# A decoder layer on eight cores: cross attention's first scores in two products instead of three, with interleaved heads and a new order

### Which function is being tuned?

```
q = query @ Wq + bq            # (112, 256): 16 heads of 16 channels
kvp = kv @ Wkv + bkv           # (375, 512)
k, v = split(kvp)
scores = einsum('bhqd,bhkd->bhqk', q, k) * scale + bias[None]   # bias = -slope_h * |distance|
attn = softmax(scores)
out = einsum('bhqk,bhkd->bqhd', attn, v) @ Wo + bo
```

### Which lines change?

Heads of a pair are interleaved: the even rows of a strip hold one head and the odd rows the other (weights, biases, masks and marker rows are permuted on the host to match). GpSimd writes the keys' rounded part twice (`k_pairs`, one copy per head of the pair) and their rest into a tile of its own (`k_rest`). Two copies per batch item then put the rest over the rows of the other head, and two more repeat the rounded query in the rows that were zero. So a product of the rounded query with a pair tile gives rounded by rounded and rounded by rest at once, and with the query's rest (still zero in the other head's rows) two products are left. Spreading keys into the strips takes 2 copies per item instead of 8. The step lists of all engines and the bank table are new.

```diff
-        k_parts = [split(f"k_parts{p}", [P, HALF, EVEN_KEYS]) for p in range(2)]
+        k_pairs = [sb(f"k_pairs{p}", [P, HALF, 2, EVEN_KEYS], F32R) for p in range(2)]
+        k_rest = sb("k_rest", [P, HALF, EVEN_KEYS], F32R)
...
                 for head in range(2):
-                    for r in range(STRIPS):
-                        row = STRIP * r + D * head
-                        sp.dma_start(k_strips[b % 2][row:row + D, :, head, 0:KEYS], k_x[row:row + D, :, 0:KEYS])\
-                            .then_inc(keys_spread, 16)
+                    sp.dma_start(k_strips[b % 2][head::2, :, head, 0:KEYS], k_x[head::2, :, 0:KEYS])\
+                        .then_inc(keys_spread, 16)
+
+            def pair_keys(b):
+
+                sp.wait_ge(s["kx_parts"], (b + 1) * HALF)
+                for head in range(2):
+                    sp.dma_start(k_pairs[b % 2][1 - head::2, :, head, :].bitcast(F32), k_rest[head::2, :, :].bitcast(F32))\
+                        .then_inc(keys_paired, 16)
+
+            def pair_queries(b):
+
+                sp.wait_ge(s["qx_parts"], b + 1)
+                for head in range(2):
+                    queries = q_parts[b % 2][0]
+                    sp.dma_start(queries[1 - head::2, head].bitcast(F32), queries[head::2, head].bitcast(F32))\
+                        .then_inc(queries_paired, 16)
...
             def scores_cross(b, j):
                 if j == 0:
-                    pe.wait_ge(s["qx_parts"], b + 1)
-                if j % 2 == 0:
-                    pe.wait_ge(s["kx_parts"], b * HALF + j // 2 + 1)
+                    pe.wait_ge(queries_paired, (b + 1) * 2 * 16)
+                    pe.wait_ge(keys_paired, (b + 1) * 2 * 16)
...
-                for a, c in ((1, 0), (0, 1), (0, 0)):
+                for a in (1, 0):
                     for r in range(STRIPS):
                         m, row, head = place(j, r)
                         mm = pe.matmul(dst[r][0:T, 0:EVEN_KEYS], q_parts[b % 2][a][row:row + STRIP, head, m, :],
-                                       k_parts[b % 2][c][row:row + STRIP, m, :], start=(a == 1), stop=(a + c == 0))
-                        if a + c == 0:
+                                       k_pairs[b % 2][row:row + STRIP, m, head, :], start=(a == 1), stop=(a == 0))
...
             def keys_parts(b, g):
                 pool.wait_ge(s["kx_sb"], b * HALF + g + 1)
                 since(pool, s["scores_x_mm"], (b - 1) * HEADS)
-                parts([t[:, g, :] for t in k_parts[b % 2]], k_x[:, g, :]).then_inc(s["kx_parts"], 1)
+                since(pool, keys_paired, b * 2 * 16)
+                keys = k_x[:, g, :]
+                nc.gpsimd.tensor_copy(k_pairs[b % 2][:, g], keys.unsqueeze(1).broadcast_to([P, 2, EVEN_KEYS]))\
+                    .then_inc(s["parts_hi"], 1)
+                n_parts[0] += 1
+                pool.wait_ge(s["parts_hi"], n_parts[0])
+                nc.gpsimd.tensor_tensor(k_rest[:, g, :], keys, k_pairs[b % 2][:, g, 0, :].bitcast(F32), ALU.subtract)\
+                    .then_inc(s["kx_parts"], 1)
```

More of the change, by code:

```diff
@@ L44 @@
 BANKS = {
[L45 to L54, removed]
[35 rows of a table removed]
@@ L90 @@
-    ("wo_s", 0): 7, ("wo_s", 1): 7, ("wo_s", 2): 2, ("wo_s", 3): 0, ("wo_x", 0): 7, ("wo_x", 1): 7, ("wo_x", 2): 5,
-    ("wo_x", 3): 6, ("x1T", 0): 5, ("x1T", 1): 0, ("x1T", 2): 0, ("x1T", 3): 6, ("x2T", 0): 0, ("x2T", 1): 5,
-    ("x2T", 2): 3, ("x2T", 3): 6,
+    ("atr_s", 0): 1, ("atr_s", 1): 1, ("atr_s", 2): 7, ("atr_s", 3): 6, ("atr_x", 0): 2, ("atr_x", 1): 5,
+    ("atr_x", 2): 7, ("atr_x", 3): 2, ("ks", 0): 2, ("ks", 1): 2, ("kx", 0, 0): 5, ("kx", 0, 1): 5,
+    ("kx", 1, 0): 3, ("kx", 1, 1): 6, ("kx", 2, 0): 6, ("kx", 2, 1): 4, ("kx", 3, 0): 1, ("kx", 3, 1): 3,
@@ new lines @@
+    ("lat", 0): 1, ("lat", 1): 0, ("logits", 0): 7, ("logits", 1): 6, ("logits", 2): 3, ("logits", 3): 2,
+    ("lows", 0, 0): 4, ("lows", 0, 1): 3, ("lows", 1, 0): 2, ("lows", 1, 1): 1, ("lows", 2, 0): 1,
+    ("lows", 2, 1): 1, ("lows", 3, 0): 2, ("lows", 3, 1): 4, ("moe", 0, 0): 6, ("moe", 0, 1): 0, ("moe", 0, 2): 3,
+    ("moe", 0, 3): 0, ("moe", 1, 0): 5, ("moe", 1, 1): 4, ("moe", 1, 2): 5, ("moe", 1, 3): 2, ("moe", 2, 0): 3,
+    ("moe", 2, 1): 4, ("moe", 2, 2): 5, ("moe", 2, 3): 0, ("moe", 3, 0): 5, ("moe", 3, 1): 3, ("moe", 3, 2): 4,
@@ L93 @@
+    ("moe", 3, 3): 1, ("moe", 3, 4): 2, ("ot", 0): 0, ("ot", 1): 5, ("ot", 2): 1, ("ot", 3): 6, ("otr_s", 0): 7,
+    ("otr_s", 1): 3, ("otr_s", 2): 6, ("otr_s", 3): 5, ("otr_x", 0): 0, ("otr_x", 1): 7, ("otr_x", 2): 0,
[35 rows of a table added]
+    ("wo_s", 0): 3, ("wo_s", 1): 2, ("wo_s", 2): 5, ("wo_s", 3): 4, ("wo_x", 0): 4, ("wo_x", 1): 5, ("wo_x", 2): 2,
+    ("wo_x", 3): 0, ("x1T", 0): 4, ("x1T", 1): 3, ("x1T", 2): 0, ("x1T", 3): 7, ("x2T", 0): 6, ("x2T", 1): 7,
+    ("x2T", 2): 1, ("x2T", 3): 6,
 }
@@ L230, in decoder_kernel @@
         keys_spread = sem("keys_spread")
+        keys_paired = sem("keys_paired")
+        queries_paired = sem("queries_paired")
         names = [
@@ L373, in _ @@
             for step, *at in (
[L374 to L378, removed]
+                (load_columns,), (load_queries,), (load_keys,), (load_xT, 1), (load_causal,), (load_kv,),
+                (load_ctx, 0), (load_rows,), (load_ctx, 1), (load_outs,), (load_x, 0), (load_cross,), (load_x, 1),
+                (load_x, 2), (spread_keys, 0), (pair_keys, 0), (load_alibi,), (load_ctx, 2), (load_x, 3),
+                (pair_queries, 0), (load_near,), (spread_keys, 1), (load_ctx, 3), (pair_keys, 1), (pair_queries, 1),
+                (stage_weights, 0), (pair_keys, 2), (spread_keys, 2), (stage_weights, 1), (pair_queries, 2),
+                (stage_weights, 2), (pair_keys, 3), (pair_queries, 3), (spread_keys, 3), (stage_weights, 3),
+                (store, 0), (store, 1), (store, 2), (store, 3),
             ):
@@ L578, in scores_cross @@
                         mm = pe.matmul(dst[r][0:T, 0:EVEN_KEYS], q_parts[b % 2][a][row:row + STRIP, head, m, :],
-                                       k_parts[b % 2][c][row:row + STRIP, m, :], start=(a == 1), stop=(a + c == 0))
-                        if a + c == 0:
+                                       k_pairs[b % 2][row:row + STRIP, m, head, :], start=(a == 1), stop=(a == 0))
+                        if a == 0:
                             mm.then_inc(s["scores_x_mm"], 1)
@@ L595, in scores_turned @@
                 if j == 0:
-                    pe.wait_ge(keys_spread, (b + 1) * 2 * STRIPS * 16)
+                    pe.wait_ge(keys_spread, (b + 1) * 2 * 16)
                 pe.wait_ge(s["q_strips_sb"], b * QUADS + j + 1)
@@ L696, in _ @@
-                (att_cross_turned, 1), (values_cross, 3, 0), (lows_turned, 2, 1), (weighted_cross, 2, 0),
-                (weighted_cross, 2, 1), (scores_turned, 2, 2), (out_cross, 1), (scores_turned, 2, 3),
-                (values_cross, 3, 1), (scores_cross, 3, 1), (experts_pair, 0, 0), (scores_cross, 3, 2),
-                (weighted_cross, 2, 2), (lows_turned, 3, 0), (weighted_cross, 2, 3), (scores_cross, 3, 3),
-                (experts_pair, 0, 1), (x2_turned, 1), (values_cross, 3, 2), (scores_turned, 3, 0),
@@ L706, in _ @@
-                (out_cross, 3), (experts_pair, 2, 0), (experts_pair, 2, 1), (experts_pair, 2, 2), (x2_turned, 3),
-                (experts_pair, 2, 3), (router, 3), (experts_pair, 3, 0), (experts_pair, 3, 1), (experts_pair, 3, 2),
-                (experts_pair, 3, 3),
+                (latent, 0), (queries_self, 0), (keys_self, 0), (latent, 1), (scores_self, 0), (queries_self, 1),
+                (values_self, 0), (scores_self, 1), (turned_self, 0, 0), (keys_cross, 0, 0), (values_cross, 0, 0),
@@ new lines, in _ @@
+                (turned_self, 0, 1), (turned_self, 0, 2), (keys_cross, 0, 1), (turned_self, 0, 3),
+                (values_cross, 0, 1), (weighted_self, 0), (turned_self, 1, 0), (values_self, 1), (keys_self, 1),
+                (out_self_turned, 0), (values_cross, 0, 2), (att_self_turned, 0), (scores_self, 2), (out_self, 0),
+                (values_cross, 1, 0), (turned_self, 1, 1), (turned_self, 1, 2), (keys_cross, 1, 0),
+                (turned_self, 1, 3), (keys_cross, 1, 1), (x1_turned, 0), (values_self, 2), (weighted_self, 1),
@@ new lines, in _ @@
+                (queries_cross, 0), (out_self_turned, 1), (turned_self, 2, 0), (turned_self, 2, 1), (scores_self, 3),
+                (turned_self, 2, 2), (att_self_turned, 1), (values_cross, 1, 1), (turned_self, 2, 3), (out_self, 1),
+                (weighted_self, 2), (turned_self, 3, 0), (out_self_turned, 2), (scores_cross, 0, 0), (values_self, 3),
+                (values_cross, 1, 2), (scores_cross, 0, 1), (x1_turned, 1), (att_self_turned, 2), (queries_cross, 1),
+                (scores_cross, 0, 2), (out_self, 2), (turned_self, 3, 1), (keys_cross, 2, 0), (turned_self, 3, 2),
@@ new lines, in _ @@
+                (lows_turned, 0, 0), (scores_cross, 0, 3), (scores_turned, 0, 0), (turned_self, 3, 3),
```

(161 more changed lines are left out.)

94 lines of the change are left out of this document (removed), and 70 rows, old and new, of the table BANKS.

### What does the profiler show before the change?

How to read it: one execution, slowest core, us unless ns; L and a number is a source line. 1 busy time by engine, 2 the same in 40 slices (tenths; PEclk the granted TensorE clock), 3 DMA queues, 4 the chain that set the end, 5 groups by cost and what they waited for, 6 DMA issues and landing times.

```text
span 142.1 us, 4825 instructions; the slowest of 8 cores (141.1 to 142.1 us)
## 1 busy us (share of the span) xinstructions
PE 130.8 (92%) x1750; PEld 101.4 (71%) x1750; DVE 101.9 (72%) x444; ACT 82.9 (58%) x218; POOL 85.5 (60%) x116
## 2 busy tenths in 40 slices
PE   6999999999999999899989989999999999999910
PEld 2698768789977687678767768876777777767800
DVE  1037973875679967967892597949966978898991
ACT  4036999999989474456649946685257553111100
POOL 8604199793994008979899996429984472061501
PEclk9999999999999999999999999999999999999997
DMA  3999942356430041023404036000000001010101
GB/s 99 212 305 309 282 146 79 72 144 178 94 74 13 5 114 40 5 44 69 148 2 150 15 63 164 28 0 5 2 5 0 5 0 35 5 32 0 35 0 32
DMA packets 5429, 10.69 MB, mean 75 GB/s; under 512 B 951, under 2 KB 3383, under 8 KB 5406
## 3 DMA queue, kind: packets, MB, share of 16 engines
q1 hardware_dynamic: 5262, 10.15, 25.6%
q10 hardware_dynamic: 144, 0.23, 0.7%
HBM read 8.38 MB, written 0.46 MB: 62 GB/s over the span
## 4 chain that ended last, share of the span: by engine, by line
PE 26%; POOL 10%; DVE 8%; issue 7%; ACT 2%; POOLq 0%; DVEq 0%; ACTq 0%
PE bank L419 9%; PE bank L603 5%; PE bank L620 4%; POOL probsT_x L1267 3%; PE bank L578 3%; POOL wexp_lo L1198 2%; PE bank L406 2%; PE bank L412 1%; DVE acc L1106 1%; POOL ctx_parts_lo L1247 1%; PE bank L400 1%; POOL k_parts_lo L1237 1%; DVE stats L993 1%; DVE lowered_x L1024 1%; POOL rstd L1204 1%
## 5 line engine op out<-in xcount | busy, mean ns | idle before, releaser
L1024 DVE CUSTOM_DVE_ANT_0 lowered_x<-bank,alibi_sb 112x375 f32<-112x375 f32 x64 | 31.5, 543 | 5.4 <-PE bank L578 5.1
L858 ACT ACTIVATE probsT_x<-bank 128x336 f32<-128x336 f32 x64 | 24.3, 456 | 9.3 <-PE bank L603 9.3
L1267 POOL TENSOR_TENSOR probsT_x<-probsT_x,near_sb 119x448 f32<-119x448 f32 x16 | 18.4, 1152 | 5.3 <-ACT probsT_x L858 5.3
L1204 POOL TENSOR_TENSOR rstd<-veps,minus_half 112x1 f32<-112x1 f32 x12 | 6.7, 561 | 21.0 <-DVE veps L997 21.0
L967 DVE CUSTOM_DVE_ANT_0 probs_s<-bank,square_sb 112x112 f32<-112x112 f32 x64 | 13.2, 269 | 5.1 <-PE bank L487 3.4
L603 PE MATMUL bank<-q_strips,k_strips 32*128 32x112 f32 x384 | 15.0, 284 | 0.6 <-DVE q_strips L1034 0.2
L603 PEld LDWEIGHTS bank<-q_strips,k_strips 32*128 32x128 f32 x384 | 12.4, 186 | 4.2 <-issue 2.9
L419 PE MATMUL bank<-wexp_hi,x2T_lo 128*112 128x512 f32 (+1 forms) x34 | 14.0, 411 | 0.0
L1229 POOL TENSOR_TENSOR probs_s<-probs_s,nmax_s 112x448 f32<-112x448 f32 x8 | 7.4, 936 | 10.6 <-DVE nmax_s L967 10.6
L419 PE MATMUL bank<-wexp_lo,x2T_hi 128*112 128x512 f32 (+1 forms) x34 | 12.9, 380 | 0.0
L620 PE MATMUL bank<-probsT_x,v_x 128*32 128x112 f32 (+1 forms) x384 | 12.4, 262 | 0.6 <-issue 0.4
(11 more groups left out here) (142 smaller groups left out, 342.8 us busy)
## 6 DMA issues: line engine op xcount, KB each, us to landing
w_stage<-in_w_staged_dram SPq DMA_DIRECT2D x4, 512.0 KB, 3.8
ctxT<-in_ctx_turned_dram SPq DMA_DIRECT2D x4, 376.0 KB, 6.5
k_strips<-k_x SPq DMA_DIRECT2D x32, 46.9 KB, 2.1
near_sb<-in_near_dram SPq DMA_DIRECT2D x1, 833.0 KB
xwkv<-in_w_kv_dram SPq DMA_DIRECT2D x1, 512.0 KB, 9.2
rows_sb<-in_rows_dram SPq DMA_DIRECT2D x1, 512.0 KB, 9.4
w_cross_sb<-in_w_cross_dram SPq DMA_DIRECT2D x1, 512.0 KB, 10.8
x_in<-in_x_dram SPq DMA_DIRECT2D x4, 112.0 KB, 10.0
```

What stands on the lines that cost most here:

```text
L858: nc.scalar.activation(probsT_x[quad % 3][:, :, r * T:(r + 1) * T], held["st", b, j, r][:, 0:NC * T].rearrange("p (c t) -> p c t", t=T), A ...
L1024: nc.vector.tensor_tensor_reduce(out=lowered_x[n % 3][:], in0=held["sx", b, j, r][0:T, 0:KEYS], in1=alibi_sb[:, m, :], scale=-1.0, scalar= ...
L1267: nc.gpsimd.tensor_tensor(probs, probs, near_sb[:, STRIPS * j:STRIPS * (j + 1), :] .rearrange("p h t -> p (h t)"), ALU.mult).then_inc(s["n ...
```

### How fast was the old version?

| | before |
|---|---|
| median of 3 runs | 144.15 us (144.05 to 144.22) |
| the profiled execution | 144.11 us, its span 142.1 us on the slowest core |
| spans of the 8 cores | 141.1 to 142.1 us |
| busy TensorE matmul / weight load | 130.8 us (92%) / 101.4 us (71%) |
| busy VectorE | 101.9 us (72%) |
| busy GpSimd | 85.5 us (60%) |
| busy ScalarE | 82.9 us (58%) |

### What happened to the run time?

The edit cost 2.0% of the run time.

The changed kernel takes 146.93 us (median of 4 runs, 146.20 to 147.72) against 144.19 us before (144.05 to 144.29). The ratio is 1.0204, with a 95% interval of 1.0138 to 1.0270: about 2.0% slower, where 2.0% faster was forecast. The cores of one execution now differ by 4.6 to 6.6 us; this holds in each of the five executions on record, with between one and six cores above 142 us, where the profiled execution of before had all eight within 1.0 us. That spread is the effect to be explained.

What follows compares the result with a forecast made beforehand. The prediction took TensorE to set the pace between 40 and 60 us, with a VectorE chain only in the last stretch. 144.15 - 3.2 (dropped products) + 0.3 (exposed waits) = 141.25 us, predicted as 141.2 us, range 139.5 to 143.7 us.

Steps and rivals of the forecast that it cites:

- TensorE sets the pace, so time taken from it comes off the end: Between 40 and 60 us TensorE's matmuls fill 18.88 of 20.00 us; time cut from the cross scores there shortens the kernel.
- A product holds the array for 0.2 us, 16 times, 3.2 us: Cross scores: dropping one of three products in each of 16 groups saves about 0.2 us each, 3.2 us in all.
- The bound of 4.1 us: Cross scores: upper bound on the saving, a third of the 12.39 us that all their matmuls cover, 4.1 us.
- The added rounding of the keys lies on GpSimd, an engine with slack: GpSimd's key rounding: 752 columns take about 0.94 us instead of some 0.47, eight times, about 3.8 us more, on slack.
- 16 copies come in and 24 go, so the queue of transfers doesn't fill; the new order hides most of the waits, 0.3 us: Query and key copies before the scores: queue doesn't fill, earlier queries and other TensorE work hide most waits, 0.3 us exposed.
- the estimate of a copy: Query and key copies before the scores: a copy of this kind lands in about 2.1 us.
- The strongest way to the other side: each batch's query copies end too late, 145.0 us: Each batch's query, GpSimd rounding, copy chain outlasts TensorE's other work: about 1 us in four batches, about 145.0 us; slower 0.12.

### Why was the prediction wrong?

The forecast was 141.2 us (139.5 to 143.7), from 144.15 us less 3.2 us of matmuls plus 0.3 us of newly exposed waits. Measured were 146.93 us, ratio 1.0204 (1.0138 to 1.0270).

**The main cause** is a transfer that the reordering moved. The 833 KB table of near positions is issued at 37.4 us instead of at 9.2 us (core 2), straight ahead of the strip copies of batch 1. Those copies (batch 1's keys spread into the strips, out of the only key buffer) then land in 4.5 to 8.1 us, the later one of each core (before: 3.3 at most). ScalarE may not overwrite that buffer until they have, TensorE waits up to 2.83 us for the bank that ScalarE would free, and on the cores that wait longest the granted clock falls to 0.50 (1.2 GHz), on the worst core from about 51 until 58 us. Issuing that table one place earlier in the list (at 26.6 us), and changing nothing else, gives 142.2 us, ratio 0.9858 (0.9838 to 0.9878): the whole loss, some 4.7 us against that kernel, hangs on this one place. Moving back the 376 KB context load that stands behind the strip copies, with the table left where it was, kept the kernel slow, at ratio 1.0153 (1.0132 to 1.0173).

**"TensorE sets the pace, so time taken from it comes off the end": half right.** With the table out of the way, a third product put back costs about 1.35 us (0.5 us either way), while its matmuls take 2.73 us of the array. Part of the time freed stays idle: in that repaired kernel TensorE has small waits at 49 to 52 us (0.57 us for ScalarE's copy of probabilities is the longest on core 2), and on four of eight cores the chain of waits runs through GpSimd at about 57 to 62 us. What each of these takes was not separated.

**"A product holds the array for 0.2 us, 16 times, 3.2 us": mis-sized by a little.** It holds it for 0.17 us, 2.7 us in all; start times rounded to 0.1 us were too coarse for this. The bound of 4.1 us was drawn rightly as a bound.

**"The added rounding of the keys lies on GpSimd, an engine with slack": its size was overestimated, and the slack is there only in part.** One rounding took 811 ns instead of the 940 ns estimated, which is 2.5 us more in all instead of 3.8. GpSimd is busy for 61% of the changed kernel's span, but in the repaired kernel (63%) the rounding (0.82 us) and the subtraction behind it (0.99 us) lie in the chain of waits of four cores, once; with a third product put back they lie in none. A low share of busy time did not show this.

**"16 copies come in and 24 go, so the queue of transfers doesn't fill; the new order hides most of the waits, 0.3 us": this is the step that failed.** The count of copies said nothing of what stands in front of them. The queue was judged by the transfers that the change adds, not by where the old ones moved: the new list has the table behind a copy that must wait for its operand, and a copy with a tight deadline right behind the table. Both could be read in the transfer lists of the two kernels. The exposed wait was 0 to 2.83 us depending on the core, and the time is the slowest core's. With an empty queue the estimate of a copy was near: 2.1 us taken, 2.3 to 2.6 us measured for the strip copies of batch 1, four times as large.

**"The strongest way to the other side: each batch's query copies end too late, 145.0 us": the direction was right, the mechanism not.** The query copies (2.5 us to landing) are not what TensorE waited for in the gap. That the time came out on this side does not confirm the mechanism. And the forecast had no term for the clock. With 12 extra matmuls laid in the gap, and the copies as late as ever, the kernel took 144.36 us, 2.6 us less than without them, and no core's clock fell. Three cores in three kernels give an estimate of the shares: a core with its copy in 2.5 us took 139.9 us, one with it in 8.0 us and the clock held 142.5 us, one with it in 8.1 us and the clock lost 144.4 us, so the wait is about 2.6 us and the clock about 1.9 us more. The Trainium skill, page "TensorE: Matmul & The Clock Gate", section "HAM oscillation — how this bites in real kernels", tells of a kernel whose waits for transfers make the clock fall, so that the next work starts at half rate. This trace agrees: between 48 and 52 us TensorE worked 1.18 us of the 4, its clock went from 1.00 to 0.50, and it stayed at 1.00 where extra work filled the gap.

**Why the table was slow enough to matter.** From 40 to 43 us, with the table in flight, the transfer engines were busy by 0.38 to 0.48 (0.29 in the microsecond before), and in the kernel that issues it early by 0.41 to 0.46 from 32 to 36 us. Loaded as 112 rows and 7 rows at the same place, the share was 1.0 from 39 to 41 us, the later strip copy landed in 2.6 to 3.1 us on seven of eight cores, and the kernel took 142.5 us, ratio 0.9875 (0.9826 to 0.9925). The Trainium skill, page "DMA: Bandwidth & Descriptors", section "Why a DMA increments its semaphore by 16 and not by 1", says that a transfer is dealt to the largest number of engines up to 16 that divides the outer dimension of both its sides. For 119 rows that is 7 of 16, an estimated share of 0.44, and the trace agrees with it; which engines carried it was not seen.

The gain of the repaired kernel over the one before is about 2.0 us. Going from three products to two accounts for about 1.35 us of it by the run that put the third back; the remaining 0.7 us belong to the new order with everything else that changed, and were not taken apart.
